# A two-layer decoder with two mixture-of-experts layers: tokens sent to their experts earlier, expert weights fetched per tile, expert outputs scattered to token rows

## The chip, the cores and the metric

The kernel runs on one core of a Trainium2 chip. The metric is the time of one execution on the device in microseconds (us); lower is better. The number given is the median of the runs, and it is compared with that of the kernel before.

## The reference, cut to what matters

The input is x (8 batches x 256 tokens x 256 features) and a context (8 x 77 x 192). Two layers follow each other; in each, every one of three parts is added to its input and normalised: an attention over the own sequence (layer 0: gated linear attention, layer 1: 16 heads within a window of 128 to either side), an attention over the context, and a mixture of experts in which each token goes to the two of eight experts with the largest logits.

```python
# layer 0: no limit; D = 256, H = 512, E = 8
top_vals, top_idx = top_k(x @ Wg, 2);  probs = softmax(top_vals)
for e in range(E):
    u, v = x @ W1[e], x @ W2[e]
    out += ((u * sigmoid(u) * v) @ W3[e]) * weights[..., e]
# layer 1: cap = int(1.25 * 2048 / 8) = 320
counts = bincount(a_e);  keep = counts <= cap      # an expert over the limit is left out whole
h = silu(buf @ w1 + b1);  y = h @ w2 + b2
out = sum over the two choices of y[a_e, p] * (a_w * keep[a_e])
```

## The kernel before, in words

All is in float32 but for masks. The 2048 tokens are 16 tiles of 128 (two per batch). The dense parts work on pairs of batches: `lockstep` writes each stage for batch 2n and batch 2n+1, one after the other, and `first_layer` and `second_layer` write out the order of all stages by hand. `play` gives each engine the stages that it has a part in, in that order; semaphores do the rest. The last pair of a layer is n = 3. Twelve of the 16 tiles (`EARLY`) are done with the layer before the last pair begins.

**The start.** SP's queue loads the first weights and inputs. ACT issues the small constants (`always`), `a_wo` and the weights of the context attention from its own queue (lines 485 to 492) and then loads its table of functions; its first copy is line 544. In the middle of layer 0 SP stores 5.1 MB of zeros over `rows_in` (lines 389 to 391).

**The router.** After the last logits of layer 0, DVE finds the two choices of all 16 tiles (`choices`), PE counts them with two matmuls (`count`), DVE turns the counts into a slot for each choice (`ranks`, `dispatch0`) and into a table `owner` that names the expert of each of 39 tiles of slots (line 943 and what follows). POOL then scatters every tile of tokens twice (first and second choice) to `rows_in`: 32 indirect DMAs (lines 1103 to 1111). In layer 1 twelve tiles are scattered (24 DMAs) at the place `between` of the last pair, ahead of POOL's next stages, and four after the last logits.

**Layer 0's experts.** While the scatters run, SP loads the weights of all eight experts, 512 KB at a time, 24 loads (lines 397 to 400); they stay in SBUF. PE goes through the 39 tiles (lines 1467 to 1510). In the step of tile j (`tile0`) it reads the expert's number from the table (line 1474), does the first half of the hidden layer (`hidden0`, line 1481, two matmuls with 512 moving columns), transposes the hidden tile of j-1 (`turn_hidden0`), does the second half, transposes the input of j+1 (`turn0`, lines 1467 to 1471) and does the outputs of j-1 (`outputs0`, line 1495, four matmuls with 256). ACT applies the gate function and copies the transposed hidden tile (lines 605 to 610), DVE copies the input's transposes, multiplies, and copies the output (lines 974 to 988). SP loads a tile's rows (line 403) as soon as the buffer is free and stores its output rows (lines 405 to 407). Ahead of the loop it issues the 2.6 MB of layer 1's weights. The output rows of each token come back by gathers: POOL issues four indirect DMAs per batch (lines 1113 to 1126), and DVE adds them to the residual with their weights (`mix`).

**Layer 1's experts.** Each expert has 384 slots (three tiles). SP loads its weights, bias and rows; PE transposes, multiplies twice (lines 1543 to 1578); ACT applies the function, DVE adds the second bias; SP stores. Then POOL gathers 32 tiles, DVE mixes and normalises pair by pair (line 1059 on), and SP stores the result (lines 474 to 478).

## Time and profile before

| | |
|---|---|
| median of 3 runs | 1323.16 us (1311.32 to 1324.25) |
| the profiled execution | 1322.15 us, of which its span 1320.3 |
| busy: PE, PE weight load, DVE, ACT, POOL | 78%, 53%, 43%, 28%, 18% |
| mean granted TensorE clock | 0.859 of full speed |
| data moved | 71.08 MB |

PE is TensorE (PEld its weight loads), DVE VectorE, ACT ScalarE, POOL GpSimd, SP the engine that here only issues DMAs. Busy means that an instruction of the engine was under way; waits, register reads and DMA issues don't count. A name such as L1481 is the line of the kernel above. `a <- b` is output and input by the program's names. The granted clock is the share of TensorE's full clock (2.4 GHz) that it had: 0.50 is 1.2 GHz.

### The profile page before, as it was taken

How to read it: one execution, taken by the hardware profiler on the slowest of the kernel's cores; microseconds unless marked ns; L12 is line 12 of the kernel's file. 1: busy time of each engine (PE TensorE's matmuls, PEld its weight loads, DVE VectorE, ACT ScalarE, POOL GpSimd, SP SyncE). 2: the span in 40 equal slices, each digit the busy share in tenths (PEclk: the TensorE clock that was granted, in tenths of full speed). 3: DMA queues.
4: the chain of work that ended last, by engine and by line, in shares of the span. 5: the costliest groups of instructions: out<-in, count | busy, mean ns of one | idle time of the engine just before them, and what ended most of it. 6: DMA issues, size and time to landing. Idle time of an engine off the chain costs nothing.

```text
span 1320.3 us, 18968 instructions
## 1 busy us (share of the span) xinstructions
PE 1025.5 (78%) x7654; PEld 698.3 (53%) x7655; DVE 572.5 (43%) x1221; ACT 365.4 (28%) x495; POOL 236.7 (18%) x244
## 2 busy tenths in 40 slices
PE   7889889798850699999948979788897878755910
PEld 3756756665640365656635657464665646443610
DVE  2544544625440122222236373744737482552217
ACT  2344234235220022222200632333153205311200
POOL 0301301202107100000032013010301107002056
PEclk9988988999875799999979888897997879666965
DMA  5010100410039411111111000000100002013776
GB/s 159 1 37 0 36 2 0 133 60 1 1 106 376 128 44 48 40 48 40 48 55 33 1 5 29 5 5 1 33 1 5 1 0 97 1 40 110 208 90 124
DMA packets 61174, 71.08 MB, mean 54 GB/s; under 512 B 12320, under 2 KB 51248, under 8 KB 61104
## 3 DMA queue, kind: packets, MB, share of 16 engines
q1 hardware_dynamic: 51168, 50.80, 12.2%
q0 software_dynamic: 6144, 16.79, 5.6%
q10 hardware_dynamic: 3792, 2.48, 0.7%
q8 instruction: 54, 0.88, 0.3%
q14 instruction: 16, 0.13, 0.0%
HBM read 46.18 MB, written 23.86 MB: 53 GB/s over the span
## 4 chain that ended last, share of the span: by engine, by line
PE 56%; DVE 21%; POOL 8%; ACT 5%; issue 4%; DMA 4%; SPq 1%; POOLq 0%; DVEq 0%; ACTq 0%
PE ps L1481 9%; PE ps L1210 6%; DVE sb_arena L700 5%; PE ps L1329 5%; PE ps L1305 5%; PE ps L1395 5%; POOL rows_in L1110 5%; PE ps L1495 4%; DVE sb_arena L704 3%; ACT sb_arena L522 3%; PE ps L1446 2%; DVE ps L723 2%; DMA sb_arena<-rows_out,sb_gath 2%; PE ps L1351 2%; DVE sb_arena L672 2%
## 5 line engine op out<-in xcount | busy, mean ns | idle before, releaser
L1481 PE MATMUL ps<-sb_arena 128*128 x312 | 150.0, 605 | 1.2 <-DVE sb_arena L976 0.2
L522 ACT ACTIVATE sb_arena<-ps 128x2048 f32<-128x2048 f32 (+2 forms) x80 | 121.3, 1532 | 57.8 <-PE ps L1287 40.4
L1083 POOL TENSOR_TENSOR sb_arena<-sb_arena,sb_neghalf 128x2 f32<-128x2 f32 x48 | 36.7, 766 | 513.4 <-DVE sb_arena L666 513.3
L1210 PE MATMUL ps<-sb_arena,sb_wreg 128*128 128x256 f32 (+1 forms) x512 | 108.7, 365 | 5.0 <-issue 4.3
L1305 PE MATMUL ps<-sb_arena 32*77 32x256 f32 (+1 forms) x1024 | 97.2, 516 | 5.6 <-ACT sb_arena L522 2.9
L1210 PEld LDWEIGHTS ps<-sb_arena,sb_wreg 128*128 128x128 f32 (+1 forms) x512 | 90.0, 197 | 20.2 <-issue 8.7
L982 DVE TENSOR_TENSOR sb_arena<-ps,sb_arena 128x512 f32<-128x512 f32 x39 | 27.0, 692 | 145.4 <-PE ps L1481 111.5
L729 DVE RECIPROCAL sb_arena<-ps 128x32 f32<-128x32 f32 x24 | 8.6, 357 | 170.6 <-PE ps L1337 169.6
L1481 PEld LDWEIGHTS ps<-sb_arena 128*128 128x128 f32 x312 | 56.5, 194 | 46.2 <-issue 44.7
L1110 POOL DMA_INDIRECT rows_in<-sb_xres,sb_scat x64 | 61.9, 967 | 91.9 <-DVE sb_scat L943 58.4
L1117 POOL DMA_INDIRECT sb_arena<-rows_out,sb_gath x32 | 30.6, 956 | 248.4 <-DMA rows_out<-sb_arena 239.4
L1495 PE MATMUL ps<-sb_arena 128*128 x312 | 74.0, 380 | 0.8 <-ACT sb_arena L610 0.8
L700 DVE TENSOR_REDUCE sb_arena<-ps 128x8 f32<-128x2048 f32 x32 | 70.7, 2283 | 5.8 <-PE ps L1267 5.8
L1329 PE MATMUL ps<-sb_arena,sb_va 77*32 77x256 f32 (+1 forms) x1024 | 71.3, 443 | 1.9 <-ACT sb_arena L522 1.8
L610 ACT ACTIVATE sb_arena<-ps 128x512 f32<-128x512 f32 x39 | 23.3, 597 | 174.8 <-PE ps L1487 174.8
L1305 PEld LDWEIGHTS ps<-sb_arena 32*77 32x77 f32 (+1 forms) x1024 | 54.5, 217 | 32.1 <-ACT sb_arena L522 13.4
L1395 PE MATMUL ps<-sb_wreg,sb_arena 128*128 128x512 f32 x128 | 64.0, 664 | 0.2 <-DVE sb_arena L754 0.2
L1495 PEld LDWEIGHTS ps<-sb_arena 128*128 128x128 f32 x312 | 56.4, 191 | 7.4 <-issue 1.5
L1470 PE MATMUL ps<-sb_ident,sb_arena 128*128 128x128 f32 x78 | 15.3, 282 | 50.4 <-DMA sb_arena<-rows_in 50.4
L704 DVE TENSOR_REDUCE sb_arena<-ps 128x16 f32<-128x1232 f32 x32 | 44.0, 1434 | 22.0 <-PE ps L1272 22.0
L1329 PEld LDWEIGHTS ps<-sb_arena,sb_va 77*32 77x32 f32 (+1 forms) x1024 | 35.8, 125 | 33.2 <-issue 12.4
L1287 PE MATMUL ps<-sb_nmTb,sb_headrow 32*77 32x256 bf16 (+1 forms) x512 | 39.0, 318 | 18.3 <-DVE ps L723 18.3
(202 smaller groups left out, 1689.4 us busy)
## 6 DMA issues: line engine op xcount, KB each, us to landing
sb_arena<-in_m_w SPq DMA_DIRECT2D x24, 512.0 KB, 12.1
rows_in<-sb_zeros SPq DMA_DIRECT2D x1, 4992.0 KB, 17.6
sb_arena<-rows_in SPq DMA_DIRECT2D x39, 128.0 KB, 2.0
rows_out<-sb_arena SPq DMA_DIRECT2D x39, 128.0 KB, 1.7
sb_arena<-in_m_w SPq DMA_DIRECT2D x16, 256.0 KB, 2.8
sb_arena<-rows_in SPq DMA_DIRECT2D x8, 384.0 KB, 4.6
rows_out<-sb_arena SPq DMA_DIRECT2D x8, 384.0 KB, 3.5
sb_arena<-in_xT SPq DMA_DIRECT2D x8, 256.0 KB, 2.7
```

The costliest lines, as they stand in the source:

```text
L522: nc.scalar.activation(dst, src, ACT.Exp).then_inc(S(f"h_PT{p}"), 1)
L700: v.tensor_reduce(b.nm[:, :, u].rearrange("p (t r) -> p r t", t=NT), bank(p, 0, RT).rearrange("p r (t k) -> p r t k", t=NT), axis=AX.X, op ...
L704: v.tensor_reduce(b.nm[:, u * RT:(u + 1) * RT, :], bank(p, 0, RT)[:, :, 0:G * M].rearrange("p r (g k) -> p r g k", g=G), axis=AX.X, op=ALU ...
L1083: g.tensor_tensor(b.rstd, b.var, neghalf[:, 0:NT], ALU.pow).then_inc(S(f"{n}_rstd{p}"), 1)
L1110: g.indirect_dma_start(rows_in[:, :], bass.IndirectOffsetOnAxis(ap=scat[:, k, t:t + 1], axis=0), xres[:, t, :], None).then_inc(S("scattere ...
L1210: ins = mm(dst[:, m * cols:(m + 1) * cols], wt[0:rows, k, m * P:(m + 1) * P], src[0:rows, k, 0:cols], start=(k == 0), stop=(k == KC - 1))
L1287: ins = mm(bank(p, r)[0:c.keys, a * L:(a + 1) * L], headrow[rows_of(r), g, 0:c.keys], bufs[p].nmTb[rows_of(r), :], start=False, stop=last, ...
L1305: ins = mm(bank(p, r)[0:c.keys, a * L:(a + 1) * L], key, b.q[rows_of(r), u // 2 if c.selfattn else u, :], start=(a == 0), stop=False, skip ...
L1329: ins = mm(bank(p, 2 + g // 2)[rows_of(r), (g % 2) * L:(g % 2 + 1) * L], b.va[0:c.keys, kt, g * RT + r, :], b.PT[0:c.keys, g, first:first ...
L1395: ins = mm(bank(p, 2 + t), b.xT[:, k, t * P:(t + 1) * P], W[wt][:, k, :], start=(k == 0), stop=(k == KC - 1))
L1481: ins = mm(bank(p, a), slots0[p].xT[:, k, :], weights0(e, a * KC * FH + k * FH, FH), start=(k == 0), stop=(k == KC - 1))
L1495: ins = mm(bank(p, 3)[:, 0:D], slots0[p].hT[:, m, :], weights0(e, 2 * KC * FH + m * D, D), start=(m == 0), stop=(m == MC - 1))
```

## The change

- **Order.** DVE's and PE's routing work for the first twelve tiles goes into the last pair of its layer as stages `choose`, `count` and `rank`; in layer 0 that is new, in layer 1 the place of `rank` is the old `between`. POOL's scatters of these tiles become stages of two tiles (four DMAs) each: in layer 0 two behind the stage `g_gw` (the gate product) and four behind `xb` of the context attention; in layer 1 four at `between` and two behind `xb`. Only four tiles (eight DMAs) are left behind the last logits.
- **Where rows lie.** Each expert has room for 2048 rows in `rows0` and `rows1`. A row is 260 floats: 256 features, the number of its choice (2 x token), and the expert's name by which DVE finds whether it was the first or the second choice.
- **Clearing.** Because slots are no longer known to be filled, ACT stores blank rows ahead of its first work: `rows0` (17.0 MB), three tiles of each expert in `rows1` (eight stores of 0.4 MB), `outs1` (4.5 MB). The old store of zeros goes. ACT waits for `a_weights` (with `a_wo`) before them.
- **Layer 0's experts.** SP keeps three weight buffers. For each tile it reads the expert's number and the first row from a table and loads 1.573 MB of weights and 128 rows. The hidden layer is now computed transposed (16 matmuls with 128 moving columns instead of four with 512), so the hidden tile needs no transposes. ACT copies outputs, DVE the input's transposes, the row numbers (`idx`) and the product. POOL scatters each output tile to `outs0` by `idx`; each batch's pairs of rows then come back by one plain load (`fetch`) instead of four gathers.
- **Layer 1's experts.** 320 slots (tiles of 128, 128 and 64); POOL scatters three parts for each expert to `outs1`; eight plain loads follow, and the last normalisation goes batch by batch, its last step on ACT.
- The loops of both expert stages are written out, without loop instructions.

```diff
 def first_layer():
...
+            if n + 1 == PAIRS:
+                out += {"g_sp": [(("choose",), 0, n)], "g_vs": [(("count",), 0, n)], "g_th": [(("rank",), 0, n)],
+                        "g_gw": sending(n, 0, 2)}.get(s, [])
...
+            if n + 1 == PAIRS and s[0] == "xb":
+                out += sending(n, 2, EARLY // CHUNK)
...
 def second_layer(n):
...
-            out += ahead if n + 1 < PAIRS else [(("early",), 0, n)]
+            out += ahead if n + 1 < PAIRS else [(("rank",), 0, n)] + sending(n, 0, 4)
...
         @block.sync
...
-            sp.wait_ge(S("memsets"), 4)
-            sp.dma_start(rows_in[0:TILES0 * P, :].rearrange("(t p) d -> p t d", p=P),
-                         zeros[:, :].unsqueeze(1).broadcast_to([P, TILES0, D])).then_inc(S("cleared"), 16)
...
+            load_weights(0)
             sp.wait_ge(S("scattered"), 16 * 2 * TILES)
+            load_rows0(0)
+            load_weights(1)
+            load_rows0(1)
+            load_weights(2)
+            later = [n for n, _ in attn_items("s1") + attn_items("x1")]
+            for j in range(TILES0 - 2):
+                sp.wait_ge(S("t_X"), j + 1)
+                sp.wait_ge(S("t_idx"), j + 1)
+                load_rows0(j + 2)
+                if j + WBUFS < TILES0:
+                    sp.wait_ge(S("t_y"), j + 1)
+                    load_weights(j + WBUFS)
+                if later:
+                    load_weight(sp, later.pop(0), "c_weights")
...
         @block.scalar
...
+            act.wait_ge(S("a_weights"), a_loads)
+            act.dma_start(rows0.rearrange("(t p) d -> p t d", p=P), blank[:, :].unsqueeze(1).broadcast_to([P, E * ROOM // P, RW])
+                          ).then_inc(S("cleared"), 16)
+            for e in range(E):
+                act.dma_start(rows1[e * ROOM:e * ROOM + ST1 * P, :].rearrange("(t p) d -> p t d", p=P),
+                              blank[:, :].unsqueeze(1).broadcast_to([P, ST1, RW])).then_inc(S("cleared"), 16)
+            act.dma_start(outs1.rearrange("(t p) d -> p t d", p=P), blank[:, 0:D].unsqueeze(1).broadcast_to([P, PICKS // P + 2, D])
+                          ).then_inc(S("cleared"), 16)
...
         @block.vector
...
+            def turned0(j):
+                b, p = slots0[j % 2], j % 2
                 dve.wait_ge(S("t_X"), j + 1)
+                v.tensor_copy(b.xT, bank(p, 2)[:, 0:D].rearrange("p (k t) -> p k t", k=KC)).then_inc(S("t_xT"), 1)
+                if j > 1:
+                    dve.wait_ge(S(f"t_out{p}"), 16 * (j // 2))
+                v.scalar_tensor_tensor(out=b.idx, in0=b.x[:, D + 1:D + 2], scalar=table[:, 3, j:j + 1], in1=b.x[:, D:D + 1],
+                                       op0=ALU.not_equal, op1=ALU.add).then_inc(S("t_idx"), 1)
...
+            turned0(0)
+            for j in range(TILES0):
+                if j + 1 < TILES0:
+                    turned0(j + 1)
+                hidden0(j)
...
         @block.gpsimd
...
+            for j in range(TILES0):
+                b = slots0[j % 2]
+                pool.wait_ge(S("t_ys"), j + 1)
+                pool.wait_ge(S("t_idx"), j + 1)
+                g.indirect_dma_start(outs0[:, :], bass.IndirectOffsetOnAxis(ap=b.idx[:, 0:1], axis=0), b.y, None
+                                     ).then_inc(S(f"t_out{j % 2}"), 16)
...
         @block.tensor
...
+            turn0(0)
+            for j in range(TILES0):
+                p, w = j % 2, w0t[j % WBUFS]
+                pe.wait_ge(S(f"t_w{j % WBUFS}"), 16 * (j // WBUFS + 1))
                 pe.wait_ge(S("t_xT"), j + 1)
+                hidden0(j, w.w1, bank(p, 0), "t_u")
+                if j + 1 < TILES0:
+                    turn0(j + 1)
+                if j > 1:
+                    pe.wait_ge(S("t_h"), j - 1)
+                hidden0(j, w.w2, bank(p, 1), "t_v")
+                if j:
+                    outputs0(j - 1)
+            outputs0(TILES0 - 1)
```

## Rows read from the trace of the kernel before

**Rows 1.** Busy times by stage, whole execution: stretch, its length, then engines, clock, DMA.

```profile
0.00:384.60 384.60, 332.36 (x2512) 239.29 (x2513) 176.45 (x372) 143.59 (x209) 62.81 (x60) 0.91 0.12 37
384.60:437.60 53.00, 1.23 (x4) 0.93 (x4) 12.10 (x49) 1.82 (x4) 30.94 (x32) 0.50 0.86 317
437.60:684.60 247.00, 233.27 (x858) 140.84 (x858) 56.89 (x119) 53.57 (x86) 6.85 (x8) 0.97 0.19 55
684.60:1176.40 491.80, 403.51 (x4068) 279.73 (x4068) 269.19 (x514) 154.13 (x177) 90.19 (x97) 0.85 0.05 15
1176.40:1200.00 23.60, 1.23 (x4) 0.93 (x4) 14.22 (x55) 1.70 (x3) 7.78 (x8) 0.50 0.30 100
1200.00:1262.00 62.00, 53.87 (x208) 36.58 (x208) 15.33 (x16) 10.59 (x17) 2.96 (x4) 0.91 0.55 163
1262.00:1320.30 58.30, 0.00 (x0) 0.00 (x0) 28.36 (x96) 0.00 (x0) 35.15 (x37) 0.53 0.75 111
```

**Rows 2.** Chain of waits, two neighbouring tiles: start, us, what.

```profile
523.46 1.73 PE ps L1495 x8
...
529.28 1.73 PE ps L1495 x8
```

**Rows 3.** Loads of a tile's rows (line 403), all 39.

```profile
DMA to landing us min/median/max: 1.8/2.0/4.2
```

**Rows 4.** Timeline of PE, stretch with 128 moving columns.

```profile
319.81 0.39 PE L1427 MATMUL ps<-sb_arena 128*128 128x128 f32 x2
...
320.48 0.39 PE L1427 MATMUL ps<-sb_arena 128*128 128x128 f32 x2
```

**Rows 5.** Busy times while the experts' weights load.

```profile
396.00:428.00 32.00, 0.00 (x0) 0.00 (x0) 3.24 (x18) 1.70 (x3) 24.37 (x26) 0.50 1.04 386
```

**Rows 6.** PE's reads of the owner table (line 1474), the first tiles.

```profile
L1474 PEldq TENSOR_LOAD <-sb_owner_i x2: 309/403/497, 440.2 to 441.6; - x2
...
L1474 PEldq SEQ_ASSERT  x1: 24/24/24, 441.0 to 441.0; - x1
```

**Rows 7.** Timeline of SP, the third load of a tile's rows.

```profile
447.60 0.35 SPq L403 DMA_DIRECT2D sb_arena<-rows_in  x1
```

**Rows 8.** Busy times in two stretches of layer 1.

```profile
723.00:726.40 3.40, 0.85 (x12) 0.31 (x4) 3.40 (x2) 0.00 (x0) 0.00 (x0) 0.99 0.00 0
726.40:729.80 3.40, 2.77 (x24) 1.81 (x28) 3.22 (x14) 1.98 (x3) 0.00 (x0) 0.50 0.00 0
```

**Rows 9.** Scatters (line 1110) while weights load.

```profile
L1110 POOL DMA_INDIRECT rows_in<-sb_xres,sb_scat x26: 956/960/1216, 395.8 to 427.7; - x26
...
DMA to landing us min/median/max: 2.4/5.5/6.0
```

**Rows 10.** Timeline of ACT at the start.

```profile
10.17 0.47 ACTq L345 DMA_DIRECT2D sb_wreg<-in_a_wo  x1
...
16.40 0.85 ACT L544 ACTIVATE sb_arena<-ps 16x256 f32<-16x256 f32 x2
```

**Rows 11.** DMA issues: size, median us to landing.

```profile
rows_in<-sb_zeros SPq DMA_DIRECT2D x1, 4992.0 KB, 17.6
...
sb_wreg<-in_a_wo ACTq DMA_DIRECT2D x1, 512.0 KB, 6.9
```

**Rows 12.** The clearing store (line 390): its time on SP.

```profile
L390 SPq DMA_DIRECT2D rows_in<-sb_zeros x1: 429/429/429, 253.6 to 253.6; - x1
```

**Rows 13.** Loads of all experts' weights (line 399), on SP.

```profile
L399 SPq DMA_DIRECT2D sb_arena<-in_m_w x24: 390/1455/3392, 384.8 to 415.0; - x24
...
DMA to landing us min/median/max: 4.5/12.1/14.1
```

**Rows 14.** Timeline of POOL, in layer 0 and in layer 1.

```profile
324.80 1.64 POOL L1137 TENSOR_TENSOR sb_arena<-sb_arena,sb_neghalf 128x8 f32<-128x8 f32 x1 [5.45 <-DVE sb_arena L797]
...
1118.47 0.96 POOL L1110 DMA_INDIRECT rows_in<-sb_xres,sb_scat  x1 [0.30 <-issue]
1119.44 0.75 POOL L1083 TENSOR_TENSOR sb_arena<-sb_arena,sb_neghalf 128x2 f32<-128x2 f32 x1
```

More of the change, by code:

```diff
@@ L137, in lockstep, with sending @@
     return [(s, p, n) for s in stages for p in range(2)]
+def sending(n, first, last):
+    return [(("scatter", k), 0, n) for k in range(first, last)]
 def first_layer():
@@ L428, in _ @@
             for n in range(1, PAIRS):
+                for p in range(2):
+                    sp.wait_ge(S(f"a_res{p}"), PAIRS + n)
+                    fetch(p, n)
                 for p in range(2):
@@ new lines, in choose, with ranks @@
+                v.tensor_tensor(masked[:, t, :], hot[:, 0, t], hot[:, 1, t], ALU.add).then_inc(S("chosen"), 1)
+            def ranks(first, last, nth, before, total):
+                t, nt = slice(first, last), last - first
+                rk, pt = view(rank, 0, (E, nt)), view(part, 0, (E, nt))
+                reset = reset_late if first else reset_early
+                begin, end = (start[:, 1, :], start[:, 0, :]) if first else (base[:, :], start[:, 1, :])
+                link(v.tensor_copy(rk, by_expert(total.rearrange("p (t e) -> p t e", e=E))))
+                link(v.tensor_tensor_scan(part[:, 0:E * nt], reset[:, :], rank[:, 0:E * nt], 0.0, ALU.mult, ALU.add))
+                v.tensor_tensor(end, begin, pt[:, :, nt - 1], ALU.add)
+                link(v.tensor_tensor(rk, pt, rk, ALU.subtract))
+                link(v.tensor_tensor(rk, rk, by_expert(before.rearrange("p (t e) -> p t e", e=E)), ALU.add))
+                link(v.tensor_tensor(rk, rk, by_expert(masked[:, t, :]), ALU.subtract))
+                link(v.tensor_tensor(rk, rk, over(begin, nt), ALU.add))
+                for k in range(2):
+                    link(v.tensor_tensor(pt, by_expert(hot[:, k, t]), rk, ALU.mult))
+                    link(v.tensor_reduce(slot[:, k, t], pt.rearrange("p e t -> p t e"), axis=AX.X, op=ALU.add))
+                v.tensor_copy(scat[:, :, t], slot[:, :, t]).then_inc(S("dispatched"), 1)
+                dve.wait_ge(S("dispatched"), nth)
@@ new lines, in choose_early, with count_early, rank_early @@
+            def choose_early(p, n, layer):
+                for q in range(2):
+                    dve.wait_ge(S(f"logits{q}"), (layer + 1) * PAIRS - 1)
+                choose(0, EARLY)
+            def count_early(p, n, layer):
+                dve.wait_ge(S("counted"), 2 * layer + 1)
+                v.tensor_copy(counts[:, :], bank(0, 3 if layer else 2)[:, 0:2 * E * EARLY]).then_inc(S("counts"), 1)
+            def rank_early(p, n, layer):
+                dve.wait_ge(S("counts"), layer + 1)
+                ranks(0, EARLY, 2 * layer + 1, counts[:, 0:E * EARLY], counts[:, E * EARLY:2 * E * EARLY])
@@ new lines, in dispatch_late, with routing @@
+            def dispatch_late(layer):
+                for q in range(2):
+                    dve.wait_ge(S(f"logits{q}"), (layer + 1) * PAIRS)
+                choose(EARLY, TILES)
+                dve.wait_ge(S("counted"), 2 * layer + 2)
+                n = E * (TILES - EARLY)
+                ranks(EARLY, TILES, 2 * layer + 2, ps[:, 4, 0:n], ps[:, 4, n:2 * n])
+                tokens()
+            def routing(layer):
+                return {"choose": lambda p, n: choose_early(p, n, layer), "count": lambda p, n: count_early(p, n, layer),
+                        "rank": lambda p, n: rank_early(p, n, layer)}
@@ L1100, in store, with scatter @@
                 pool.wait_ge(S(f"h_out{p}"), c.at(n) + 1)
-                g.tensor_copy(xres[:, tile:tile + NT, :], bufs[p].xo).then_inc(S("store"), 1)
-            def scatter(dispatched, batches, first, last):
+                g.tensor_copy(xres[:, tile:tile + NT, 0:D], bufs[p].xo).then_inc(S("store"), 1)
+            def scatter(first, last, rows, dispatched, batches):
                 pool.wait_ge(S("dispatched"), dispatched)
-                pool.wait_ge(S("cleared"), 16)
+                pool.wait_ge(S("cleared"), 16 * (E + 2))
+                pool.wait_ge(S("picks"), 1)
                 pool.wait_ge(S("store"), batches)
@@ L1187, in _ @@
-            for p in range(2):
-                rstd("a", p, 3 * PAIRS - 1)
+                play(order, stages | {"store": lambda p, n: store(p, n, X1), "scatter": lambda p, n, k: scatter_early(p, n, k, 1)})
+            scatter(EARLY, TILES, rows1, 4, 2 * B)
+            for e in range(E):
+                b = experts1[e % 2]
+                pool.wait_ge(S("e_ys"), e + 1)
+                pool.wait_ge(S("e_idx"), e + 1)
+                for t, (_, rows) in enumerate(PARTS1):
+                    g.indirect_dma_start(outs1[:, :], bass.IndirectOffsetOnAxis(ap=b.idx[0:rows, t:t + 1], axis=0), b.y[0:rows, t, :], None
+                                         ).then_inc(S(f"e_out{e % 2}"), 16)
@@ L1548, in turn1 @@
                 ins.then_inc(S("e_X"), 1)
-            def expert1(e, p, h, first=False, last=False):
-                b = experts1[p]
-                pe.wait_ge(S(f"e_w{p}"), 64 * (h + 1))
+            count(4, bank(1, 0), EARLY, TILES)
+            turn1(0)
+            for e in range(E):
+                p, b = e % 2, experts1[e % 2]
+                pe.wait_ge(S(f"e_w{p}"), 64 * (e // 2 + 1))
                 pe.wait_ge(S("e_xT"), e + 1)
+                if e:
+                    pe.wait_ge(S("e_h"), KC * e)
```

729 lines of the change are left out of this document (306 added, 423 removed).

## The prediction

> **What bounds the kernel now.** I read the busy times by stage first [rows 1]. They cut the execution into seven stretches: layer 0 up to its last logits (384.6 us), its dispatch (53.0), its 39 expert tiles up to the first mix (247.0), layer 1 up to its last logits (491.8), its dispatch (23.6), its eight experts (62.0), and the gathers with the last normalisation (58.3). PE is busy for 233 of the 247 us of the tiles and for about a fiftieth of the first dispatch, where POOL has 30.9 us in 32 scatters. So one stretch is PE's, one is POOL's, and the last belongs to gathers (POOL 35.2 of 58.3 us). The chain of waits then shows the tiles' beat: one tile's outputs start 5.82 us after the last one's [rows 2], with nothing between but PE. A tile's rows, 128 KB, land 2.0 us after their issue at the median [rows 3], and no weights move there: all experts' weights were loaded during the scatters.
>
> **The change, part by part.** All durations are of the profiled execution: span 1320.3 us, 1322.15 us in all, which is 1 us under the median of the runs.
>
> *PE's work per tile.* The hidden layer's four matmuls with 512 moving columns become sixteen with 128, and the four transposes of the hidden tile go. Back to back, three matmuls of this new shape take 0.67 us in the trace, 0.223 each [rows 4]. Sixteen are 3.57 us; outputs stay at 1.73; the two transposes of the input take about 0.24. That is 5.54 against 5.82: a gain of 0.28 a tile if PE still sets the beat.
> The Trainium skill (TensorE: Matmul & The Clock Gate, section The mechanism) says that a weight load runs beside a matmul only where it goes to another row group. By it the 32 full-array loads of a tile would stand in the open, some 5 us more a tile. The trace disagrees: matmuls of this shape follow one another every 0.223 us, loads and all [rows 4].
>
> *Weights per tile.* Each tile now fetches its expert's 12 KB per partition, 1.573 MB. While the experts' weights loaded, the queues moved 386 GB/s [rows 5]: 4.07 us per set. Bandwidth alone would do (1.84 MB in 5.5 us is 334 GB/s). The order on SP does not. SP issues set j+3 after the outputs of tile j, and the rows of tile j+3 come behind it in program order. PE wants those rows in the very step that has just begun, before the second half of its hidden layer: the step goes first half, transposes of the next tile, second half, outputs of the tile before. So a step contains:
> - semaphore 0.1, then the table entry read into a register: on PE the like takes 0.8 us, from 440.2 to the end of its check at 441.0 [rows 6];
> - weights and rows in one queue: a lone 128 KB load lands after 2.0 us [rows 3], of which 0.34 is data, so 1.66 + 4.07 + 0.34 = 6.07. The second issue (another 0.8 and 0.4) hides under the weights. That a load waits for what was issued before it is seen in the one at 447.60, right behind layer 1's weights [rows 7]: it is the longest of the 39, 4.2 us [rows 3];
> - PE from there: 0.24 + 1.78 + 1.73 + 0.2 of handoffs = 3.95; its first half (1.78) is hidden in the wait.
> Together 6.97 + 3.95 = 10.9 us. PE stands still for about 5 us in each step. After a stretch in which PE was busy for 0.85 of 3.4 us, the granted clock fell from 2.4 to 1.2 GHz for the next [rows 8]. Losses lie between none and the doubling of all that follows the wait (+3.8); I take 1.5. The beat is 12.5 us (bounds 5.5, PE alone, and 14.7).
> There is a second loop behind it: tile j's product waits on DVE behind an index that waits for the scatter of tile j-1. Output copy 0.6 (ACT's mean in that stretch [rows 1]), POOL 1.2, landing 5.5 (what scatters took while weights loaded; 2.4 the shortest [rows 9]), index 0.2, product 0.7, outputs 1.73, handoffs 0.3: 10.2 us. It is not last, but it keeps the beat above 7.1 even if nothing collides.
> 36 steps at 12.5 are 450 us. The first two tiles (two weight sets in front of them) cost 15.3, the last two 9.1, the last scatter with the two plain loads that replace the gathers 7.4, layer 1's weights (2.6 MB in the same queue) 6.7: 488.5 against 247. **+241.5.**
>
> *Clearing.* One store of 5.1 MB from SP in the middle of layer 0 becomes ten stores on ACT's queue ahead of all its work: 17.0, eight times 0.4, and 4.5 MB. ACT first waits until a_wo has landed (10.17 + 6.9 = 17.1 [rows 10, 11]); now its first copy is at 16.40 [rows 10]. A lone large store lets its queue go after 0.43 us [rows 12], but the 24 weight loads took 1.455 us each at the median to issue, up to 3.4, against 0.39 for the fastest [rows 13]: a queue that is full holds its engine. Behind the first store nine more must be accepted. 20.2 MB go at 290 GB/s (the old store: 17.6 us [rows 11]) to 386: 70 to 52 us, I take 60; some 4.7 MB can be outstanding (12.1 us of landing [rows 13] at 386 GB/s), so 12 less: ACT is free at 17.1 + 48, and with its table load 1.3 its first copy is at 66 to 68. Nothing else can start without it. **+52**; bounds +6.5 (all ten accepted at 0.45 each) and +85 (24.7 MB at 290 GB/s).
> The Trainium skill (Perfetto Trace Analysis, section DMA Instruction — HWDGE) says that the sequencer is free only once all descriptors are generated, and that the generator is locked meanwhile. The old store does not fit that (0.43 us for 17.6 us of data); by it ACT would also be held for the last 4.5 MB, 68 instead of 52.
>
> *Layer 0's last pair.* choose, count and rank of twelve tiles enter DVE's order, some 25 operations at 0.25 (49 took 12.1 us [rows 1]). DVE then waits for a count that PE makes only after the value projections, so the decay sums start about 5 us late: +5.3. Eight scatters at 1.27 us stand on POOL ahead of the rms at 324.80 [rows 14], which had waited for its input: they end 10 us after the gate product, +5.8. Sixteen more lie on an idle POOL. Together **+11** (bounds 0 and 20).
>
> *Layer 0's dispatch.* From the logits to the first scatter it is 11.2 us (384.6 to 395.8 [rows 9]); with four tiles instead of sixteen and no table in between, about 6.7. Then eight scatters instead of 32: 7 x 1.27 + 0.96 + 2.4 = 12.2. So 19 instead of 53: **-34** (bounds -28 and -38).
>
> *Layer 1.* Its rstd at 1119.44 came straight behind the last of 24 scatters [rows 14]; sixteen end 10 us earlier: -4. Its dispatch is shorter by 5.5. Experts: 320 slots for 384 shorten PE's work from 6.7 to about 6, but three scatters per expert put the same loop around them: addition 1.1, POOL 3.7, landing 2.4, index and handoffs 0.7 = 7.9 us each, +7 over all. The end loses 32 gathers (POOL 35 us [rows 1]) and keeps DVE's 3.4 us for each of eight batches behind the plain loads: -15. **-17.5** (bounds -30 and +5).
>
> Sum: 52 + 11 - 34 - 17.5 + 241.5 = +253, so 1322 + 253 = **1575 us**. Differences below 1% are about what a measurement of this kernel can't tell from none.
>
> **Rivals.**
> - *ACT's stores are all accepted at once.* For it: the old store let SP go at once [rows 12]; against it: the held weight loads [rows 13]. 1575 - 45.5 = 1530.
> - *The rows don't wait behind the weights* (engines take both at once). Then the scatter loop sets 10.2 us: 36 x 2.3 less, 1492. Against it: the 4.2 us at 447.60.
> - *PE's clock stays down through the tiles.* 14.7 a step: 1656. For it: one idle stretch in every step. Against: the clock rose again within 7 us elsewhere.
> - *Faster.* Rows and product are always early enough, because loads and scatters land far faster than in the trace, and ACT is not held: PE sets 5.6 a tile, the stretch takes 238. 6.5 + 11 - 34 - 17.5 - 9 = -43, 1279. It decides once a tile's rows land within 1.8 us of the step's start with 1.6 MB ahead of them; a lone load needs 2.0.
>
> **How the numbers follow.** Forecast 0.50 (its own range 1520 to 1640), stores accepted 0.22, no queueing 0.13, clock down 0.10, faster 0.05. 1440 to 1660 takes in all but the last, and combinations of the second with the third. Slower by over 1%: 0.94; within 1%: 0.01; faster: 0.05.
>
> **What would show it.** In the new profile: steps of 11 to 14 us between outputs of tiles; the transposes of the input waiting for the rows' load, about 5 us each; DMA busy under half of the time there; ACT's first copy near 67 us and PE idle before it; ACT's issues of the later stores long; eight scatters between the last logits and the tiles; a stretch of about 20 us for the dispatch. A beat under 8 us would refute the queue argument; a first copy before 30 us the one on the stores.

## The result, and the profile after

The changed kernel takes **1616.63 us** (median of 10 runs, 1604.38 to 1624.6) against 1322.01 us (median of 10): the ratio is 1.225, 95% interval 1.219 to 1.230. It is slower, by 22%. The forecast was 1575 us with a range of 1440 to 1660; the profiled execution took 1617.37 us, of which the span is 1615.6.

The same cuts as in [rows 1], made in the changed kernel (columns as there), with the first stretch and the last pair of layer 0 cut off as well:

```profile
0.00:76.90 76.90, 11.53 (x40) 7.66 (x40) 2.27 (x12) 1.29 (x2) 0.19 (x4) 0.66 1.05 317
76.90:358.90 282.00, 253.13 (x1893) 182.08 (x1894) 132.39 (x274) 107.42 (x158) 46.95 (x42) 0.89 0.11 33
358.90:457.30 98.40, 76.90 (x584) 55.83 (x583) 48.11 (x111) 35.09 (x51) 39.02 (x38) 0.83 0.09 33
457.30:480.90 23.60, 1.10 (x5) 0.97 (x5) 9.34 (x43) 1.70 (x3) 7.89 (x8) 0.50 0.39 122
480.90:1007.60 526.70, 289.08 (x1638) 272.10 (x1638) 48.61 (x120) 38.28 (x78) 37.38 (x39) 0.75 0.39 139
1007.60:1494.00 486.40, 400.65 (x4068) 277.28 (x4068) 265.87 (x505) 154.23 (x177) 66.36 (x72) 0.86 0.05 16
1494.00:1515.40 21.40, 1.06 (x4) 0.93 (x4) 7.69 (x36) 0.43 (x3) 7.78 (x8) 0.50 0.42 132
1515.40:1581.60 66.20, 53.91 (x208) 34.19 (x208) 15.62 (x40) 9.74 (x17) 22.54 (x24) 0.91 0.46 133
1581.60:1615.60 34.00, 0.00 (x0) 0.00 (x0) 23.42 (x80) 8.62 (x16) 7.18 (x8) 0.50 0.52 185
```

The kernel before, cut at the same places of layer 0:

```profile
0.00:16.40 16.40, 6.79 (x23) 4.27 (x25) 2.35 (x12) 1.28 (x1) 0.19 (x4) 1.00 0.88 263
16.40:299.30 282.90, 253.23 (x1912) 182.97 (x1910) 132.33 (x274) 107.50 (x159) 46.97 (x42) 0.91 0.11 35
299.30:384.60 85.30, 72.34 (x580) 52.05 (x579) 41.77 (x86) 34.81 (x50) 15.65 (x14) 0.88 0.00 1
```

The difference of each stretch beside the term of the forecast:

| stretch | before | after | difference | forecast |
|---|---|---|---|---|
| to ACT's first copy | 16.4 | 76.9 | +60.5 | +52 |
| layer 0, first three pairs | 282.9 | 282.0 | -0.9 | 0 |
| layer 0, last pair | 85.3 | 98.4 | +13.1 | +11 |
| last logits to the tiles | 53.0 | 23.6 | -29.4 | -34 |
| 39 tiles, to the first mix | 247.0 | 526.7 | +279.7 | +241.5 |
| layer 1 to the end | 635.7 | 608.0 | -27.7 | -17.5 |
| span | 1320.3 | 1615.6 | +295.3 | +253 |

PE now works for 289 of the 527 us of the tiles; in [rows 1] it was 233 of 247. The granted clock there fell from 0.97 to 0.75. What a step looks like stands in the timeline of all engines (start, duration, engine, line, operation; in brackets the idle time and what ended it; weight loads left out; the first line is cut by the edge of the window):

```profile
507.79 0.81 PE L1499 MATMUL ps<-sb_arena 128*128 128x256 f32 x3
...
509.30 0.96 POOL L1174 DMA_INDIRECT outs<-sb_arena,sb_idx  x1 [12.84 <-ACT sb_arena L654]
509.35 0.34 SPq L421 DMA_DIRECT2D sb_arena<-in_m_w  x1
...
510.97 0.34 SPq L426 DMA_DIRECT2D sb_arena<-rows  x1
516.16 0.22 DVE L1024 SCALAR_TENSOR_TENSOR sb_idx<-sb_arena,sb_table 128x1 int32<-128x1 f32 x1 [11.78 <-DMA outs<-sb_arena,sb_idx]
516.30 0.69 DVE L1033 TENSOR_TENSOR sb_arena<-ps,sb_arena 128x512 f32<-128x512 f32 x1
517.05 0.69 PE L1483 MATMUL ps<-sb_ident,sb_arena 128*128 128x128 f32 x2 [6.67 <-DMA sb_arena<-rows]
517.53 3.08 PE L1489 MATMUL ps<-sb_arena 128*128 128x128 f32 x16
...
520.45 1.89 PE L1499 MATMUL ps<-sb_arena 128*128 128x256 f32 x8
522.18 1.95 PE L1489 MATMUL ps<-sb_arena 128*128 128x128 f32 x16
```

A step lasts 13.74 us, and it can be added up along the lines: outputs end at 508.60, the weights are issued 0.75 later, the rows another 1.62 later, they land after 6.0 (5.9 at the median of all 39) and PE's transposes begin 0.08 behind that, at 517.05; then come 0.48 for the transposes, 2.92 for the second half of the hidden layer and 1.89 for the outputs. Two things arrive almost together: the scatter of the tile before (the index at 516.16 waited for it) and the rows. The waits alone don't say which of them counts. DVE's wait for the scatter is the longer one in sum, 445.3 us against PE's 249.3 for the rows. The experiments had to tell.

At the start, ACT's timeline shows the clearing (compare [rows 10]). The first store lets ACT go after 0.41 us. Of the eight behind it, the first took 47.5 us to issue and the others 1.1 to 1.2 each (the second line holds all eight; the last one gives their shortest, median and longest time in ns):

```profile
17.93 0.41 ACTq L523 DMA_DIRECT2D rows<-sb_blank  x1
18.36 56.12 ACTq L526 DMA_DIRECT2D rows<-sb_blank  x8
74.51 1.05 ACTq L528 DMA_DIRECT2D outs<-sb_blank  x1
75.59 1.28 ACT L530 ACT_TABLE_LOAD   x1 [75.59 <-issue]
76.89 0.64 ACT L581 ACTIVATE sb_arena<-ps 16x256 f32<-16x256 f32 x2
...
L526 ACTq DMA_DIRECT2D rows<-sb_blank x8: 1103/1157/47456, 18.4 to 73.4; - x8
```

### The profile page after: what moved, and what is told of

It reads as the page before. It is cut to its first block, busy times and chain, and to the rows that moved or that the text cites. A ratio compares the mean times of both kernels' runs of the same rounds, so it can differ in the third digit from the quotient of the medians.

```text
span 1615.6 us, 20001 instructions
## 1 busy us (share of the span) xinstructions
PE 1087.4 (67%) x8438; PEld 831.1 (51%) x8438; DVE 553.3 (34%) x1220; ACT 356.8 (22%) x502; POOL 235.3 (15%) x243
## 3 DMA queue, kind: packets, MB, share of 16 engines
q1 hardware_dynamic: 38352, 94.17, 17.1%
## 4 chain that ended last, share of the span: by engine, by line
issue 33%; PE 32%; DVE 18%; POOL 6%; ACTq 4%; ACT 4%; DMA 3%; SPq 0%; POOLq 0%; DVEq 0%
PE ps L1215 5%; PE ps L1334 4%; DVE sb_arena L752 4%; PE ps L1310 4%; PE ps L1400 4%; ACTq L526 3%; DVE sb_arena L756 3%; ACT sb_arena L559 3%; POOL outs L1174 2%; PE ps L1453 2%; DVE ps L775 2%; PE ps L1356 2%; POOL rows L1143 1%; PE ps L1373 1%; DVE sb_arena L724 1%
## 5 line engine op out<-in xcount | busy, mean ns | idle before, releaser
L1489 PEld LDWEIGHTS ps<-sb_arena 128*128 128x128 f32 x1248 | 205.6, 254 | 3.0 <-issue 1.0
L1489 PE MATMUL ps<-sb_arena 128*128 128x128 f32 x1248 | 206.4, 337 | 0.7 <-DVE sb_arena L1021 0.7
L1483 PE MATMUL ps<-sb_ident,sb_arena 128*128 128x128 f32 x78 | 26.4, 440 | 249.3 <-DMA sb_arena<-rows 249.3
L1024 DVE SCALAR_TENSOR_TENSOR sb_idx<-sb_arena,sb_table 128x1 int32<-128x1 f32 x39 | 8.5, 219 | 445.3 <-DMA outs<-sb_arena,sb_idx 445.3
L1483 PEld LDWEIGHTS ps<-sb_ident,sb_arena 128*128 128x128 f32 x78 | 11.1, 201 | 256.7 <-DMA sb_arena<-rows 256.7
L1174 POOL DMA_INDIRECT outs<-sb_arena,sb_idx x39 | 37.4, 959 | 490.8 <-ACT sb_arena L654 490.8
L654 ACT ACTIVATE sb_arena<-ps 128x256 f32<-128x256 f32 x39 | 15.0, 384 | 421.0 <-PE ps L1499 421.0
L1115 POOL TENSOR_TENSOR sb_arena<-sb_arena,sb_neghalf 128x2 f32<-128x2 f32 x40 | 30.5, 762 | 524.0 <-DVE sb_arena L718 524.0
L1499 PE MATMUL ps<-sb_arena 128*128 128x256 f32 x312 | 76.4, 390 | 0.4 <-DVE sb_arena L1033 0.4
L1143 POOL DMA_INDIRECT rows<-sb_xres,sb_scat x64 | 62.3, 973 | 79.0 <-DVE sb_scat L934 60.8
L1499 PEld LDWEIGHTS ps<-sb_arena 128*128 128x128 f32 x312 | 59.8, 202 | 7.5 <-DVE sb_arena L1033 0.6
L1292 PE MATMUL ps<-sb_nmTb,sb_headrow 32*77 32x256 bf16 (+1 forms) x512 | 38.5, 317 | 19.0 <-DVE ps L775 18.9
## 6 DMA issues: line engine op xcount, KB each, us to landing
rows<-sb_blank ACTq DMA_DIRECT2D x1, 16640.0 KB, 54.4
outs<-sb_blank ACTq DMA_DIRECT2D x1, 4352.0 KB, 18.9
```

The costliest lines, as they stand in the source:

```text
L1143: g.indirect_dma_start(rows[:, :], bass.IndirectOffsetOnAxis(ap=scat[:, k, t:t + 1], axis=0), xres[:, t, :], None).then_inc(S("scattered") ...
L1174: g.indirect_dma_start(outs0[:, :], bass.IndirectOffsetOnAxis(ap=b.idx[:, 0:1], axis=0), b.y, None).then_inc(S(f"t_out{j % 2}"), 16)
L1489: ins = mm(to[:, m * P:(m + 1) * P], w[:, k, m * P:(m + 1) * P], slots0[j % 2].xT[:, k, :], start=(k == 0), stop=(k == KC - 1))
L1499: ins = mm(bank(p, 3)[:, 0:D], slots0[p].hT[:, m, :], w0t[j % WBUFS].w3[:, m, :], start=(m == 0), stop=(m == MC - 1))
```

## The experiments

Each kernel is the changed one with the edit shown; where it builds on another edit, the text in front of its result says so. Where no interval is given, there is one time. Single times carry some 12 us of difference in layer 0's pace (last section), so lengths of stretches decide, not totals.

### The clearing: how much of it holds ACT

**All ten stores on SP.** They stand behind the loads of the last pair, where the old store stood.

```diff
 SP:  for n in range(1, PAIRS): ... loads(p, n, True)
+     wait a_weights; the ten stores of blank rows
 ACT: load_weight(act, n, "x0_weights")
-     wait a_weights; the ten stores of blank rows
```

> The changed kernel, with its ten clearing stores issued by SP behind the loads of the last pair (where the old store stood) and no longer by ACT at the start. Theory (ACT was held while its queue was full, and nothing else could begin): the first ACT copy goes back from 76.9 us to about 17, the stores lie beside layer 0's last pair for nothing, total 1616 - 60 = 1556 us. Rival (the 24.7 MB have to be paid for anywhere, since they take the DMA engines for some 70 us): at least 20 of the 60 us come back in layer 0's last pair or before the first scatter, 1576 or more.

Measured: 1568.87 us. Layer 0's last pair takes 102.2 us here against 98.4, and the output scatters of the tiles begin 40.8 instead of 38.5 us after the last logits. The start gave 59 us back (ACT's first copy at 17.95 instead of 76.89). Beside busy queues some 6 us of it returned, and 4 more in the tiles. So the total lies between the 1556 of the theory and the 1576 of the rival; the theory holds for the larger part.

**Only the first store on ACT.** This one tells whether a store as such holds its issuer.

```diff
 ACT: wait a_weights; the store of 17.0 MB
-     the other nine stores
 SP:  for n in range(1, PAIRS): ... loads(p, n, True)
+     the other nine stores
```

> The changed kernel, with only the first clearing store (17.0 MB) left on ACT at the start and the other nine given to SP behind the last pair's loads. Theory (a large store lets its issuer go, and only what is issued behind it on a full queue is held): ACT's first copy comes at about 21 us instead of 76.9 although the same 54 us of stores run beside it; total as with all ten on SP, 1569, or a few us more if layer 0's first inputs share the engines. Rival (whoever issues 17 MB, or whoever reads beside them, is held until they are through): first copy at 65 to 75 us, total 1605 or more.

Measured: 1553.02 us. ACT's timeline:

```profile
19.09 0.41 ACTq L528 DMA_DIRECT2D rows<-sb_blank  x1
19.53 1.28 ACT L530 ACT_TABLE_LOAD   x1 [19.53 <-DMA sb_wreg<-in_a_wo]
20.82 0.64 ACT L581 ACTIVATE sb_arena<-ps 16x256 f32<-16x256 f32 x2
```

The largest of the ten stores, 17.0 of 24.7 MB, costs ACT 0.41 us. The first copy is at 20.8 us, with that store under way beside it until it landed, 58.0 us after its issue. What held ACT was the second issue on a queue that the first had filled. The total is 16 us under the 1569 that was expected. 12 of them are layer 0's pace (last section): its first three pairs took 270.3 us here and 282.0 with all ten stores on SP.

### Two loops in a tile's step

**Rows ahead of weights.**

```diff
             load_rows0(0)
+            load_rows0(1)
             load_weights(1)
-            load_rows0(1)
             load_weights(2)
...
                 load_rows0(j + 2)
-                if j + WBUFS < TILES0:
-                    sp.wait_ge(S("t_y"), j + 1)
-                    load_weights(j + WBUFS)
+                if j and j + WBUFS - 1 < TILES0:
+                    sp.wait_ge(S("t_y"), j)
+                    load_weights(j + WBUFS - 1)
```

> The changed kernel, with SP issuing a tile's rows ahead of that tile's weights instead of behind them. Theory (the rows' load waits in the queue behind 1.57 MB of weights, and that sets the beat of 13.8 us; behind it stands the loop through the scatter's landing and the index): the beat falls to that loop, about 10.3 us (output copy 0.8, landing 6.8, index 0.2, product 0.7, outputs 1.8), total 1616 - 36 x 3.5 = 1490. Rival A (the DMA engines are simply full): beat above 13, total above 1590. Rival B (rows are the only thing that PE waits for): the beat falls to the weights' landing plus their issue, 7.7, total about 1397.

**Four index buffers.**

```diff
-                if j > 1:
-                    dve.wait_ge(S(f"t_out{p}"), 16 * (j // 2))
-                v.scalar_tensor_tensor(out=b.idx, ...
+                if j > 3:
+                    dve.wait_ge(S(f"t_out{p}"), 16 * (j // 2 - 1))
+                i = j // 2 % 2
+                v.scalar_tensor_tensor(out=b.idx[:, i:i + 1], ...
```

> The changed kernel, with four index buffers instead of two, so that DVE no longer waits for a scatter to land before it makes the next index and the product behind it. Theory (the rows' load sets the beat, the scatter loop is 3.5 us shorter): no change, 1600 to 1625 us, although DVE's largest wait, 445 us on the scatter, goes. Rival (the scatter loop sets the beat, as DVE's idle time suggests): the beat falls by 3 us or more, total 1510 or less.

**Both.**

> Both edits together: rows ahead of weights, and four index buffers. Theory (two loops one behind the other): only now the beat falls below 10, to what three weight buffers allow, a set issued when a tile's outputs are done and wanted one step later: 0.8 + 6.9 = 7.7 us, total 1616 - 36 x 6.1 = 1397. Rival (the two waits have one cause, contention in the queues, so that each alone brings half of it): no more than the larger of the two single gains.

Measured: rows first 1567.11 us (1490 expected), four index buffers 1609.15 (1600 to 1625), both **1362.86** (1397). The mean beat comes from the starts of the first and the last of the 39 output scatters, over 38 steps:

| kernel | first and last | mean beat |
|---|---|---|
| changed | 495.5, 1001.3 | 13.3 |
| rows first | 499.1, 947.4 | 11.8 |
| four index buffers | 488.3, 996.6 | 13.4 |
| both | 486.6, 749.0 | 6.9 |

The last two steps have no loads before them (6.0 and 1.7 us in the changed kernel) and pull the mean down. The 36 steps before them average 13.8, 12.2, 13.9 and 7.0 us.

They stand in the group of these scatters (line, count, shortest/median/longest ns, first and last start), with their landing. In the changed kernel:

```profile
L1174 POOL DMA_INDIRECT outs<-sb_arena,sb_idx x39: 958/958/962, 495.5 to 1001.3; - x39
...
DMA to landing us min/median/max: 2.4/6.9/7.1
```

So DVE's longest wait, 445 us, was worth nothing by itself. With four index buffers it is gone, DVE waits for PE instead, and the beat stays (the 8 us less of the total arose before the tiles: layer 0 ended 7 us earlier in that run, by its pace). The rows' load was last. Behind it stood a second loop only 1.5 us shorter; the expectation had put it 3.5 us shorter. Its length is read from the run with rows first:

```profile
702.76 3.78 PE L1499 MATMUL ps<-sb_arena 128*128 128x256 f32 x8 [4.46 <-DVE sb_arena L1033]
...
706.58 0.38 ACT L654 ACTIVATE sb_arena<-ps 128x256 f32<-128x256 f32 x1 [9.65 <-PE ps L1499]
707.24 0.96 POOL L1174 DMA_INDIRECT outs<-sb_arena,sb_idx  x1 [11.40 <-ACT sb_arena L654]
707.62 0.35 SPq L421 DMA_DIRECT2D sb_arena<-in_m_w  x1
...
714.32 0.22 DVE L1024 SCALAR_TENSOR_TENSOR sb_idx<-sb_arena,sb_table 128x1 int32<-128x1 f32 x1 [11.28 <-DMA outs<-sb_arena,sb_idx]
714.46 0.69 DVE L1033 TENSOR_TENSOR sb_arena<-ps,sb_arena 128x512 f32<-128x512 f32 x1
715.06 0.42 DVE L1021 COPY sb_arena<-ps 128x256 f32<-128x256 f32 x1
715.20 3.67 PE L1499 MATMUL ps<-sb_arena 128*128 128x256 f32 x8 [3.92 <-DVE sb_arena L1033]
```

The four output matmuls (x8, two records each) took 3.78 us, twice their 1.89: PE had stood idle for 4.46 us, and the granted clock during them was 0.50, so 1.2 GHz:

```profile
702.80:706.50 3.70, 3.70 (x9) 2.98 (x10) 0.24 (x1) 0.00 (x0) 0.00 (x0) 0.50 0.13 36
```

The scatter landed 7.1 us after its issue, with the next weights issued 0.4 us behind it; without weights beside it a scatter lands after 2.4 (the run with weights kept, below). Here the loop is 12.4 us, 2 more than the 10.3 expected, and these are PE's clock.

### What remains with both edits

With both edits the beat is 6.9, where 7.7 was expected; some of its steps take 5.5 us, PE's own time, and others 7 to 10. PE's chief wait is for weights (us in total, times, longest):

```profile
PE ps L1490 <- DMA sb_arena<-in_m_w: 42.8, 27, 2.6
```

**Five weight buffers** (`WBUFS = 5`, two of them behind the slots).

> As the run with both edits (rows ahead of weights, four index buffers), with five weight buffers instead of three. Theory (there, a step waits for a set of weights that could only be issued one step before; the queues themselves can do more): the beat falls from 7.2 to PE's own 5.8 to 6.0, total 1363 - 36 x 1.3 = 1316. Rival (1.84 MB a step is what the queues give at the 250 to 300 GB/s that the steps with a load in flight show, whatever the number of buffers): the beat stays at 6.9 or more, total above 1350.

Measured: 1345.98 us, beat 6.2 (494.2 to 730.2). The beat is nearer to the theory (5.8 to 6.0) than to the rival (6.9 or more). The total isn't (1316 against 1350), since the tiles also start later: the first output scatter comes 48.6 us after the last logits, against 41.0 with three buffers. PE's chief wait is for rows again, 51.6 us in 26 waits. The first, 20.0 us, is the one before the first tile, which every version has; the next is 9.5 us, because the third tile's rows were issued behind four sets of weights (issued at 474.8, transposes at 488.1). So more buffers put more bytes ahead of a tile's rows. What holds the beat at 6.2 was not tested further. Between 560 and 660 us the queues moved 278 GB/s with three buffers (first row) and 299 with five:

```profile
560.00:660.00 100.00, 83.22 (x604) 75.19 (x602) 18.09 (x43) 13.99 (x29) 13.47 (x14) 1.00 0.77 278
```

```profile
560.00:660.00 100.00, 90.39 (x664) 84.56 (x665) 19.87 (x48) 15.61 (x32) 14.40 (x16) 1.00 0.84 299
```

**Weights kept.** All experts' weights are loaded once, and PE works as in the kernel before. DVE again copies the outputs and ACT the transposed hidden tile.

```diff
+            for e in range(E):
+                sp.dma_start(ew[:, e, :], dram["m0_w"][e:e + 1, :, :] ...
...
-                load_weights(j + WBUFS)
...
-                        ins = mm(to[:, m * P:(m + 1) * P], w[:, k, m * P:(m + 1) * P], slots0[j % 2].xT[:, k, :],
+                    ins = mm(bank(j % 2, a), slots0[j % 2].xT[:, k, :], weights0(e, off + k * FH, FH), ...
```

> The changed kernel with four index buffers, but the experts' weights all loaded once behind the last logits and kept, and the hidden layer computed as in the kernel before (512 moving columns, hidden tile transposed): no weights move during the tiles. Theory: PE sets a beat of 5.8; PE starts some 12 us later than in the changed kernel, since 12.6 MB must land first (33 us at 386 GB/s, against 23.5); total 1616 - 36 x 7.9 + 12 = 1344. If the scatters' landing falls to 2 to 3 us without the weights, nothing else is near the bound. Rival (scatters to token rows hold the loop by themselves): beat 7 or more, total above 1385.

Measured: 1329.08 us. The beat is 5.8 in every step but the last two, and the scatters land after 2.4 us at the median, not 6.9:

```profile
L1161 POOL DMA_INDIRECT outs<-sb_arena,sb_idx x39: 958/958/962, 496.1 to 714.4; - x39
...
DMA to landing us min/median/max: 2.4/2.4/4.0
```

```profile
445.90:482.00 36.10, 1.22 (x5) 0.99 (x5) 9.32 (x43) 1.88 (x4) 7.89 (x8) 0.50 0.94 386
482.00:716.00 234.00, 230.58 (x858) 141.68 (x858) 61.55 (x158) 42.42 (x78) 37.40 (x39) 0.99 0.19 54
```

The first row of the second fence shows the price: 36.1 us from the last logits to the first tile, in which 386 GB/s flow, against 23.6. The total is 15 us under the 1344 expected; layer 0's pace is 12 of them (367.8 us from ACT's first copy to the last logits, against 380.2 in the changed kernel). Pushing outputs to token rows is no bound of its own. The weights per tile made it one.

### What the early routing costs and saves

**Scatters of layer 0 late**, the routing early.

```diff
-                        "g_gw": sending(n, 0, 2)}.get(s, [])
+                        }.get(s, [])
...
-            if n + 1 == PAIRS and s[0] == "xb":
-                out += sending(n, 2, EARLY // CHUNK)
...
+            scatter(0, EARLY, rows0, 1, B)
             scatter(EARLY, TILES, rows0, 2, B)
```

> The changed kernel with the 24 early scatters of layer 0 moved behind the last logits (choose, count and rank stay in the last pair). Theory (the early routing costs the last pair 13 us, 7.5 on DVE and the rest on POOL, and saves 24 scatters at 1.27 us): the last pair, 98.3 us from logits to logits, becomes 93 to 94; the stretch from the last logits to the first tile, 23.5 us, becomes 47 to 54 (the early slots are known, so the first scatters don't wait for the last routing). Total 1616 + 20 to 27. Rival (POOL's early scatters cost nothing, all 13 us are DVE's): the last pair stays at 98, total 1616 + 25 to 31.

Measured: 1625.92 us. Last pair and dispatch, at the clock that layer 0 had in this run:

```profile
350.50:443.10 92.60, 73.70 (x584) 54.19 (x582) 48.23 (x111) 34.92 (x50) 17.92 (x17) 0.86 0.01 2
```

The run with five buffers had that clock too, and all scatters early:

```profile
349.90:445.90 96.00, 74.57 (x584) 54.98 (x582) 48.08 (x111) 34.95 (x50) 38.99 (x38) 0.85 0.10 34
```

So POOL's scatters cost the last pair 3.4 us. The other part can be read from the last run below, whose layer 0 had the same pace and no early routing: its last pair took 82.2 us, so choose, count and rank cost 10.4. At that pace the early routing costs 13.8 us in all. PE's first transposes come 42.1 us after the last logits (443.1 to 485.2) instead of 23.6: 24 scatters put off cost 18.5 us, less than their 30, since they need not wait for the last routing. The theory had this stretch at 47 to 54 us and the total at 1636 to 1643, so it put the cost of late scatters too high; of the miss in the total some 12 us are layer 0's pace.

### A version that beats both

**Weights kept, clearing on SP, four index buffers.**

> The resident-weights kernel of the run above, with the clearing stores issued by SP behind the last pair's loads. Theory (parts are independent): 48 us less than that run, some 1290 us, which is 2% below the kernel before. Rival (the clearing, which ends some 80 us after it begins, delays the loads of all experts' weights behind it on the same queue, or the last pair): no more than 30 us less.

Measured (median of 4): 1279.62 us, ratio to the kernel before 0.972 (0.966 to 0.979). That is 49 us less than with weights kept alone, as the theory had it. Its last pair of layer 0 still takes 102.4 us.

**Routing where DVE and POOL wait.**

```diff
-                out += {"g_sp": choose, "g_vs": count, "g_th": rank, "g_gw": sending(n, 0, 2)}
+                out += {"g_mask": choose, "g_mix": count, "g_y": rank}
...
-                out += sending(n, 2, EARLY // CHUNK)
+                out += sending(n, 0, EARLY // CHUNK)
```

> The combined kernel (resident weights, clearing on SP, four index buffers) with layer 0's choose behind the mask stage, count behind the mix, rank behind the gate product, and all 24 early scatters behind the context attention's biased copy. Theory (the 13 us that the last pair of layer 0 lost are DVE operations ahead of the decay sums and eight scatters ahead of the rms, both movable to where these engines wait): the last pair falls from 102 us to 90 to 94, total 1279 - 9 = 1270. Rival (the scatters, 30 us in one piece on POOL, now end behind the pair's last rstd, or DVE's 6 us come in front of something else): no gain or a loss.

Measured (median of 4): 1268.87 us, ratio 0.960 (0.954 to 0.967). The last pair, before this edit and with it (the clearing beside both, layer 0 at the same pace in both):

```profile
300.70:403.10 102.40, 75.80 (x584) 55.23 (x583) 48.06 (x111) 35.09 (x50) 39.06 (x38) 0.82 0.41 130
```

```profile
300.50:389.00 88.50, 74.02 (x584) 53.20 (x583) 49.28 (x111) 35.01 (x50) 39.07 (x38) 0.87 0.47 150
```

The same operations at other places cost 14 us less in this stretch, where 8 to 12 were expected; the medians differ by 11. Which of the moved operations brought it was not tested apart.

**Clearing one pair earlier.**

> As the run before it, with the clearing stores behind the loads of the third pair instead of the fourth. Theory (the last pair shares its DMA engines with the stores, which cost it 4 us): 3 to 5 us less. Rival (the last pair's own loads now wait in the queue behind 24.7 MB, and PE waits for them): 5 us or more longer. If both are small: no difference that can be measured.

Measured (median of 4): **1266.49 us**, ratio 0.962 (0.956 to 0.967): no difference from the run before it that can be told. The third pair carries the stores without a loss (88.8 us at 131 GB/s; 88.7 without them, last section):

```profile
205.30:294.10 88.80, 78.88 (x629) 57.20 (x628) 43.51 (x90) 35.63 (x53) 15.66 (x14) 0.94 0.42 131
294.10:380.30 86.20, 71.91 (x584) 52.61 (x582) 49.31 (x111) 34.97 (x50) 39.09 (x38) 0.88 0.11 38
380.30:416.00 35.70, 1.08 (x5) 0.95 (x5) 9.33 (x43) 1.70 (x3) 7.87 (x8) 0.50 0.95 390
```

**And without early routing in layer 0.**

> As the run before it (weights kept, clearing behind the third pair's loads, four index buffers), but layer 0's choose, count, rank and 24 scatters of the first twelve tiles stand behind the last logits: no early dispatch in layer 0. Theory (early dispatch takes 24 scatters of 1.27 us and some 7 us of routing off that stretch, but here the first tile then waits for 12.6 MB of weights, which land 36 us after the last logits, so that only the rest of the gain counts): the last pair 2 to 4 us shorter (86.2 to 83), the stretch from last logits to PE's first tile 36 us longer by 16 to 20, total 1266 + 13 to 17. Rival (weights kept make early dispatch pointless: scatters hide beside the weights either way): within 5 us of that run.

Measured (median of 4): 1272.45 us, ratio 0.970 (0.963 to 0.978).

```profile
290.90:373.10 82.20, 68.57 (x580) 49.82 (x578) 44.88 (x98) 34.97 (x51) 15.67 (x14) 0.92 0.00 1
373.10:424.10 51.00, 2.23 (x8) 1.85 (x8) 13.27 (x57) 1.70 (x3) 31.09 (x32) 0.50 0.83 333
```

The stretches say that early routing is worth 11.3 us here (82.2 + 51.0 against 86.2 + 35.7), with 4.0 paid in the pair and 15.3 gained behind it (16 to 20 were expected there). The medians differ by 6 us, and the intervals of the two ratios overlap: by the times alone it isn't settled.

## Why the prediction was right or wrong

**The sign and the order of the terms were right**, and each stretch moved the way that was written. The sum fell short by 42 us. The tiles and the clearing miss 47; the last pair and the dispatch miss 7 more, and layer 1 with the end, forecast 10 too long, hides part of it. So the total is nearer than the terms.

- *The tiles: +241.5 forecast, +279.7 measured.* The chain that was forecast (table entry, weights, rows behind them, transposes, second half, outputs) is the chain of the timeline. Moving the rows ahead of the weights took them out of PE's waits. The clock loss was forecast as 1.5 us per step, and it is that: from the transposes on, a step takes 5.29 us, against 3.89 for the same work at the full clock (607.42 to 611.31 us in the run with both edits, granted clock 1.00), so 1.4. The mis-sized term is "1.66 + 4.07 + 0.34 = 6.07" from the issue of the weights to the landed rows. It took 7.6: a set of weights landed after 6.9 us, not 5.73, and the rows 0.7 later. The 386 GB/s of [rows 5] were measured with several loads under way; in the run with weights kept, too, the first of the eight sets took 6.3 us to land. With 1.66 us as a fixed part, 6.9 us would be some 300 GB/s; that is an estimate, and no run parts the fixed time from the rate. That the second issue "hides under the weights" was right. The first 36 steps averaged 13.84 us: 36 x (13.84 - 12.5) are 48 us too few, of which 10 came back at the first and last tiles, which were costed too high.
- *The rival without queueing* (1492) named the loop through the scatter, and the text gave it 10.2 us. That loop is there, right behind the other, but it is 12.2 to 12.4 us long: landing 7.1 instead of 5.5, and outputs at half the clock, 3.8 instead of 1.73. Output copy and POOL, 1.8 in the sum, took only 0.7 up to the issue, from which landing is counted. So that rival could not have brought more than 1.6 us per step. With both loops cut the beat is 6.9, and PE waits for weights in 27 steps.
- *The clearing: +52 forecast, +60.5 measured.* ACT was held until 65.9 us; the forecast said 17.1 + 48 = 65.1. The mis-sized term is what follows: the remaining eight issues were taken as free, and took 1.05 to 1.2 us each, 9.7 together. The rival that all stores are accepted at once fell. That the blank rows' first store alone costs nothing was seen in [rows 12] and confirmed at three times the size. The Trainium skill (Perfetto Trace Analysis, section DMA Instruction — HWDGE) lets the sequencer go once all descriptors are generated, and gives no time for that. The prediction read it as a hold as long as the data. That reading doesn't fit: the issue of 17.0 MB took 0.41 us and that of the last 4.5 MB 1.05, while their data landed after 54.4 and 18.9.
- *The last pair: +11 forecast, +13.1 measured.* Forecast were 5.3 on DVE and 5.8 on POOL. The timeline shows the scores 7.5 us late and the gated tile's transposes 12 us late, so DVE's part was larger and POOL's smaller. The runs at the quicker pace put POOL's at 3.4 and that of choose, count and rank at 10.4.
- *The dispatch: -34 forecast, -29.4 measured.* Logits to first scatter were 6.8 us (6.7 forecast). The last scatter then took 4.6 us to land instead of 2.4, with the first tile's weights beside it, and the load of the first rows, 2.1, was not in the sum.
- *Layer 1 and the end: -17.5 forecast, -27.7 measured.* Against [rows 1]: layer 1 itself -5.4 (forecast -4), its dispatch -2.2 (-5.5), the experts +4.2 (+7), and the end -24.3 (-15). The end was under-costed: gathers, mix and normalisation of 58.3 us became 34.0.
- *PE's gain of 0.28 us a tile* stayed invisible. When nothing else binds, the transposed form (five buffers, steps of 5.5 at the least) and the old form (5.8) differ by that much.
- *The matmuls of the new shape*: half a tile's eight (sixteen records), weight loads included, take 1.95 us at the full clock (the last line of the step above), and the next work starts 1.78 us after them (607.64 to 609.42 us with both edits), 0.22 each, as forecast. The loads stay hidden. By the sentence of the Trainium skill (TensorE: Matmul & The Clock Gate, section The mechanism) that a weight load overlaps a matmul only where its row group differs, they would have stood in the open; the trace disagrees with it here by these numbers. The section also lets loads into a background buffer run ahead; no run here can show that buffer.

## What to carry to other kernels

When a loop streams what used to lie still, write down every loop that passes through a transfer, each with the landing time that it has beside the others' traffic. Two that are some 1.5 us apart made either single remedy look poor (49 and 8 us), while both remedies together were worth 254. Layer 0's pace has a part in the totals: nearly all of the 8 and some 12 of the 254. The longest wait in a table need not be the one that counts. And before a large store is put ahead of an engine's work: one costs nothing, but whatever is issued behind it on that queue waits for it.

## What the runs showed of the hardware that was not expected

- **Landing grows with neighbours.** A scatter of 128 KB landed after 2.4 us with quiet queues and after 6.9 us with a set of weights issued just behind it. A tile's rows landed after 5.9 us behind a set of weights and after 2.1 ahead of it (medians of the changed kernel and of the run with rows first). A set of 1.57 MB took 6.9 us beside one scatter and one load of rows and 6.3 as the first of eight, while the eight together moved at 386 to 390 GB/s.
- **The clock pays twice.** An idle gap of 4.5 us ahead of the outputs doubled them from 1.89 to 3.78 us, and they stood in the very loop that had caused the gap: 2 of its 12.4 us are the clock's.
- **The same code in layer 0 runs at two paces.** Two undisturbed pairs took 92.4 us each in some executions, at a mean granted clock of 0.91, and 88.8 in others, at 0.94, with nearly equal counts of instructions:

```profile
172.50:264.90 92.40, 82.63 (x630) 59.53 (x630) 43.60 (x90) 35.63 (x53) 15.66 (x14) 0.91 0.05 14
```

```profile
171.40:260.10 88.70, 78.76 (x630) 57.13 (x629) 43.59 (x90) 35.56 (x53) 15.67 (x14) 0.94 0.05 14
```

  The first is the changed kernel, the second the one with both edits. Over layer 0 that makes some 12 us (380.2 against 368.3 from ACT's first copy to the last logits). Runs of the kernel before lie a little further apart: 1309.03 us at a mean clock of 0.869 and 1324.46 at 0.859. The pace can change within an execution (second pair 90.9, third 88.8 us with four index buffers). What chooses it was not found.
